# A gated delta-rule layer on Trainium2: the output chain and second merge of a unit spread over two steps, the gate projection in another bank

## Chip, cores and metric

The kernel runs on all 8 cores of one Trainium2 chip. Each core computes 128 of the 1024 output rows (its own tile) of a four-part network and the 128 rows of the other half of its sequence as context; the cores exchange nothing. The metric is the device time of the slowest core, in microseconds (us).

## What is computed

The input x (4 sequences of 256 rows by 256) passes through ternary feed-forward, softmax attention, ternary feed-forward, FP4 feed-forward, the linear attention layer, and FP4 feed-forward. Only the linear layer is changed. Cut to what matters:

```python
mixed = silu(causal_conv4(x @ W_qkv.T))            # q, k: 16 heads of 128; v: 32 heads of 128
z = x @ W_z.T
beta, g = sigmoid(x @ W_b.T), -exp(A_log) * softplus(x @ W_a.T + dt_bias)
q, k = l2norm(q) * DK**-0.5, l2norm(k)
decay = exp(gc_i - gc_j) * tril                     # gc: cumulative sum of g in a chunk
A = -(k_beta @ k.T * decay) * strict
Tm = inverse(I - A)
u, kcd = Tm @ v_beta, Tm @ (k_beta * exp(gc))
v_new = u - kcd @ S
out = (q * exp(gc)) @ S + (q @ k.T * decay) @ v_new
S = S * exp(g_last) + (k * exp(g_last - gc)).T @ v_new
y = (out * rsqrt(mean(out**2) + eps) * norm_w * silu(z)) @ W_out.T
```

## The kernel before

The linear layer is worked off in 16 units, one key head with its two value heads each, with chunks as long as a tile (128 rows, tiles OTHER and OWN). A unit passes through three stages.

Front (class Front): `proj` (L862) multiplies the normalized input by the unit's q, k and v weights into banks 0 and 1 (two channel blocks each, the pairs 0 and 1); `taps` (ACT, L931) scales the last tap into cv, `conv` (DVE, L975) adds the other three, shifts 1 to 3, from the same banks; `tanh` and `silu` (L944, L983, L985) follow. `zproj` (L913) projects the gate z into bank 1, which the convolutions must have left, `tanhz` (L964) and `gatez` (L1007) turn it into zg. `squares` (L891), `kturn` (L886) and `vturn` (L903) write bank 3 (sums of squares of the l2 norms, k and v turned into rows), `clamp`, `small`, `powers`, `ktoken` and `vtoken` (L992, L999, L1038, L949, L956) take them from there. `decays` (L872, L875) builds the decays in bank 2, `decay` (ACT, L939) takes their exponential, `gram` (L920, L922) multiplies k and q in bank 2, and `systems` (DVE, L1021, L1025) makes the unit's four triangular systems and its attention matrix.

Middle: the systems of two units go to memory and come back as 16x16 diagonal blocks, which POOL inverts in four pieces (class Diagonals: `invert` L1116 and L1119, `spread` L1150). Three merges (levels 4, 5, 6; class Middle) put 16-wide inverses together to 128: `merge_z` (PE, L1202 at level 4, L1206), `mask_z` (DVE, L1262 or L1267), `merge_w` (PE, L1220 at level 4, L1225, L1230), `keep_inv` (ACT, L1242, L1247, L1252), each waiting for the one ahead.

Back: `solve_other` (L1286), `scale_vs` (L1345), `new_state` (L1293), `keep_state` (L1350), `read_state` (L1301), `right_side` and `scale_qs` (DVE, L1384 and L1393, which writes qse), `solve_own` (L1309), `scale_v` (ACT, L1357), `attend` (L1318), `out1` (DVE, L1404), then the output chain: `out_squares` (ACT, L1366), `variance` (DVE, L1409), `root` (POOL, L1425), `normal` (DVE, L1417), `turn_out` (PE, L1328, bank 3), `keep_onT` (ACT, L1376), `out_proj` (PE, L1337).

The order on each engine is written out by hand: `tensor_unit`, `scalar_unit`, `vector_unit` and `gpsimd_unit` list what step i of the unit loop does. In a step stand the front of unit i (f0) and of unit i-1 (f1), the merges of units i-5 (m5) and i-6 (m6), and the back of units i-6, i-7 and i-8 (b6, b7, b8), so steps 8 to 15 have all parts, steps 0 to 4 the front alone. `transfers` does the same for the loads on SP. Behind step 16 the functions `tensor_last` and the like work off units 11 to 15, with 13 and 15 in a second lane (banks 0 to 2). Engines meet by semaphores: each method waits for the counters that it lists and counts up its own. An engine takes its instructions in order, so a wait holds all behind it.

## Time and profile before

| | |
|---|---|
| median of 3 runs | 517.0 us (512.94 to 517.41) |
| the profiled execution | 515.78 us |
| its span, slowest core (core 1) | 514.0 us, granted clock 0.820 |
| spans of the 8 cores | 501.1 to 514.0 us, clock 0.820 to 0.846 |
| PE busy, share of the span | 385.4 us, 75% |
| DVE, ACT, POOL busy | 303.8, 223.3, 167.4 us |

The span runs from the first to the last instruction of a core; the execution's own time is 1.8 us more. PE is TensorE (PEld its weight loads), DVE VectorE, ACT ScalarE, POOL GpSimd. Arrows in a row mean "waited for". The clock is the share of full speed (2.4 GHz) that was granted to TensorE.

### The profile page before, as it was taken

To read this page: it belongs to the slowest core of one execution; us is meant where nothing else is said; L and a number is where in the kernel's file an instruction comes from. 1 tells how busy PE (TensorE), PEld (TensorE's weight loads), DVE (VectorE), ACT (ScalarE), POOL (GpSimd) and SP (SyncE) were. 2 spreads that over 40 slices of the span, in tenths; PEclk is the share of its full clock that TensorE was granted. 3 is DMA by queue.
4 is the path that set the end of the run, shared out by engine and by line. 5 is a ranking of instruction groups with operands and counts; after the bars stand their busy time and mean duration, and the time that the engine had idled before them with its cause. 6 is when DMAs were issued, how large, how long until landed. Compare 5 with 4: busy or idle time off the path is not lost.

```text
span 514.0 us, 10783 instructions; the slowest of 8 cores (501.1 to 514.0 us)
## 1 busy us (share of the span) xinstructions
PE 385.4 (75%) x4126; PEld 299.5 (58%) x4126; DVE 303.8 (59%) x822; ACT 223.3 (43%) x577; POOL 167.4 (33%) x365
## 2 busy tenths in 40 slices
PE   0376875848573688867997898889888978897955
PEld 0265554636352466656776686667666756675734
DVE  2878799957643567665466557656766554223132
ACT  2421544633234143333544655565556544446232
POOL 3204014010406022554524527337255273161020
PEclk9997776768785678785887989899999897678586
DMA  7791000000000024433242143323422112103000
GB/s 227 211 257 55 0 2 0 2 0 1 0 1 1 18 68 125 123 54 89 61 101 85 18 115 104 62 71 104 109 83 66 49 43 42 50 11 73 23 1 11
DMA packets 47555, 32.32 MB, mean 63 GB/s; under 512 B 28176, under 2 KB 39952, under 8 KB 47504
## 3 DMA queue, kind: packets, MB, share of 16 engines
q1 hardware_dynamic: 46736, 29.07, 21.3%
q0 software_dynamic: 624, 2.23, 1.6%
q8 instruction: 33, 0.54, 0.4%
q10 hardware_dynamic: 144, 0.33, 0.2%
q14 instruction: 18, 0.15, 0.1%
HBM read 26.06 MB, written 5.57 MB: 62 GB/s over the span
## 4 chain that ended last, share of the span: by engine, by line
PE 41%; DVE 16%; ACT 8%; issue 6%; POOL 4%; DMA 2%; SPq 0%; ACTq 0%; DVEq 0%; POOLq 0%
PE bank L862 9%; DVE cod L975 5%; PE bank L913 3%; ACT arena L1242 3%; PE bank L1220 2%; PE bank L1225 2%; PE bank L891 2%; PE bank L1286 2%; PE bank L1206 2%; PE bank L1337 2%; PE bank L1293 2%; PE bank L549 2%; ACT arena L1366 2%; PE bank L536 2%; DVE arena L1267 1%
## 5 line engine op out<-in xcount | busy, mean ns | idle before, releaser
L975 DVE SCALAR_TENSOR_TENSOR cod<-bank,taps,cod 128x128 f32<-128x128 f32 x192 | 73.6, 442 | 25.6 <-ACT cod L931 25.2
L862 PE MATMUL bank<-xnT,w_mix 128*128 128x256 f32 (+1 forms) x256 | 63.4, 412 | 0.0
L862 PEld LDWEIGHTS bank<-xnT,w_mix 128*128 128x128 f32 x256 | 53.2, 236 | 7.9 <-issue 0.3
L913 PE MATMUL bank<-w_z,xnT 128*128 128x256 f32 x64 | 26.6, 558 | 26.5 <-DVE cod L975 26.5
L931 ACT ACTIVATE cod<-bank,taps 128x128 f32<-128x128 f32 (+1 forms) x64 | 24.4, 446 | 34.6 <-PE bank L862 18.1
L1033 POOL TENSOR_TENSOR hid<-softmax_space 128x384 f32<-128x384 f32 x16 | 18.2, 1138 | 51.0 <-DVE softmax_space L983 42.1
L913 PEld LDWEIGHTS bank<-w_z,xnT 128*128 128x128 f32 x64 | 15.2, 261 | 30.6 <-issue 28.6
L1119 POOL TENSOR_TENSOR tern<-tern,arena 64x14 f32<-64x14 f32 (+6 forms) x112 | 29.3, 261 | 8.8
L1116 POOL TENSOR_TENSOR arena<-tern 64x14 f32<-64x14 f32 (+6 forms) x112 | 28.7, 256 | 7.7
L1425 POOL TENSOR_TENSOR softmax_space<-softmax_space,power 128x2 f32<-128x2 f32 x16 | 11.1, 696 | 60.3 <-DVE softmax_space L1409 60.2
L1267 DVE COPY arena<-bank 32x128 f32<-32x128 f32 (+1 forms) x48 | 16.1, 336 | 22.6 <-PE bank L1206 21.4
L1242 ACT ACTIVATE arena<-bank 32x256 f32<-32x256 f32 x64 | 24.0, 375 | 11.1 <-PE bank L1220 9.9
L377 POOL TENSOR_SCALAR rstd<-mv 128x1 f32<-128x1 f32 x11 | 2.4, 218 | 74.6 <-DVE mv L353 74.6
L388 PE MATMUL bank<-consts,xn 128*128 128x128 f32 x22 | 5.0, 361 | 25.8 <-DVE xn L363 25.8
L1206 PE MATMUL bank<-arena 32*32 32x32 f32 (+1 forms) x384 | 20.6, 220 | 4.6 <-ACT arena L1242 4.0
L1038 POOL TENSOR_TENSOR softmax_space<-softmax_space,power 128x2 f32<-128x2 f32 x16 | 11.2, 702 | 37.8 <-DVE softmax_space L992 37.7
L1206 PEld LDWEIGHTS bank<-arena 32*32 32x32 f32 (+1 forms) x384 | 16.7, 131 | 11.1 <-ACT arena L1242 7.3
L964 ACT ACTIVATE hid<-bank 128x256 f32<-128x256 f32 x16 | 6.2, 384 | 37.0 <-PE bank L913 37.0
L1384 DVE SCALAR_TENSOR_TENSOR rhs<-bank,heads,softmax_space 128x128 f32<-128x128 f32 x28 | 8.5, 347 | 21.6 <-PE bank L1301 21.3
L1225 PEld LDWEIGHTS bank<-arena 32*32 32x32 f32 (+1 forms) x384 | 16.1, 130 | 8.6 <-issue 5.3
L1247 ACT ACTIVATE arena<-bank 32x128 f32<-32x128 f32 (+1 forms) x48 | 14.3, 299 | 14.9 <-PE bank L1225 9.4
L1409 DVE SCALAR_TENSOR_TENSOR softmax_space<-softmax_space 128x2 f32<-128x2 f32 x16 | 2.6, 160 | 30.8 <-ACT arena L1366 30.7
(243 smaller groups left out, 1017.4 us busy)
## 6 DMA issues: line engine op xcount, KB each, us to landing
w_mix<-in_w_mix SPq DMA_DIRECT2D x16, 512.0 KB, 4.2
w_z<-in_w_z SPq DMA_DIRECT2D x16, 256.0 KB, 2.7
w_out<-in_w_out SPq DMA_DIRECT2D x16, 256.0 KB, 3.1
systems<-arena SPq DMA_DIRECT2D x16, 256.0 KB, 4.5
arena<-in_w_up SPq DMA_DIRECT2D x1, 1024.0 KB, 9.5
arena<-in_w_gate SPq DMA_DIRECT2D x1, 1024.0 KB, 12.2
arena<-in_w_down SPq DMA_DIRECT2D x1, 1024.0 KB, 16.7
arena<-in_up POOLq DMA_DIRECT2D x1, 1024.0 KB, 15.3
```

Source lines behind the costliest of these rows:

```text
L862: mm = pe.matmul(bank[pair][:, j * T + first:(j + 1) * T], w_mix[u % 2][:, k, c * P:(c + 1) * P], xnT[:, k, first:T], start=(k == 0), stop ...
L913: mm = pe.matmul(bank[1][:, 0:256], xnT[:, k, OWN * P:(OWN + 1) * P], w_z[u % 2][:, k, :], start=(k == 0), stop=(k == DC - 1))
L931: act.activation(cv[:, dst], bank[c // 2][:, src], ACT.Copy, scale=taps[:, u, c, TAPS - 1:TAPS]).then_inc(s["tap"], 1)
L975: dve.scalar_tensor_tensor(cv[:, dst], bank[c // 2][:, src], taps[:, u, c, TAPS - 1 - shift:TAPS - shift], cv[:, dst], ALU.mult, ALU.add). ...
L1033: pool.tensor_tensor(sq[:, :], kq[self.r][:, :], kq[self.r][:, :], ALU.mult).then_inc(s["sq"], 1)
L1116: finished(pool.tensor_tensor(step, a[:, j * SMALL + j + 1:(j + 1) * SMALL].unsqueeze(2).to_broadcast(shape), xi[:, j, 0:j].unsqueeze(1).t ...
L1119: finished(pool.tensor_tensor(xi[:, j + 1:, 0:j], xi[:, j + 1:, 0:j], step, ALU.add))
L1206: mm = pe.matmul(bank[self.z_bank][odd, at], system[even, odd], self.inv[even, g, 1, h, even], start=True, stop=True)
L1225: mm = pe.matmul(bank[self.w_bank][even, q * w:(q + 1) * w], z[odd, q, :], invT[odd, odd], start=True, stop=True)
L1242: act.activation(self.inv[rows, :, :, :, rows].rearrange("p g k h c -> p (g k h) c"), bank[self.w_bank][rows, 0:8 * 2 * w].rearrange("p (n ...
L1247: act.activation(self.inv[even, :, 0, :, odd], bank[self.w_bank][even, 0:4 * w].rearrange("p (g h c) -> p g h c", g=2, h=2), ACT.Copy)\
L1267: dve.tensor_copy(zm[self.lane][level][odd, :, :], z[odd, :, :]).then_inc(self.s["zm"], 1)
```

## The change

The parts of a unit are placed anew. `proj` and `taps` and `conv` are split into pair 0 and pair 1. Proj's first half needs only the third shift of pair 0. `zproj` writes bank 2 and stands behind proj; so `decays` waits for gatez. merge_w 5, attend, merge_z 6 and turn_out move from the end of a step behind proj of the next one, out_squares and keep_onT with them (keep_onT and turn_out belong to b8 now, where they belonged to b7). `squares` takes over kturn's waits on bank 3, the one for keep_onT with the unit of the same step. `tanh` is done in the unit's own step. merge_z at level 4 waits for the masks of the unit before, and merge_w 4 for its inverse. On POOL powers moves behind own_decay. In the tail the same shift leads to a new list: unit 13's merges stand ahead of unit 12's, and the out_proj of units 12 and 13 between the merges of 14 and 15.

```diff
+SYSTEM_LAG, LAST_LAG = 1, 8
 UNIT_STEPS = NK + 1
...
@@ -847,26 +847,26 @@
                 def __init__(self, u):
                     self.u, self.r = u, u % RING
 
-                def proj(self, pe):
-                    u = self.u
-                    pe.wait_ge(s_wmix[u % 2], 16 * (u // 2 + 1))
-
-                    pe.wait_ge(s["conv"], 12 * u)
-                    for pair in range(2):
-                        if pair:
-                            pe.wait_ge(s["zg"], u)
-                        for j in range(2):
-                            c = 2 * pair + j
-                            first = QFIRST if c == 0 else 0
-                            for k in range(DC):
-                                mm = pe.matmul(bank[pair][:, j * T + first:(j + 1) * T],
-                                               w_mix[u % 2][:, k, c * P:(c + 1) * P], xnT[:, k, first:T],
-                                               start=(k == 0), stop=(k == DC - 1))
-                        mm.then_inc(s["proj"], 1)
+                def proj(self, pe, pair):
+                    u = self.u
+                    if pair == 0:
+                        pe.wait_ge(s_wmix[u % 2], 16 * (u // 2 + 1))
+
+                    if u:
+                        pe.wait_ge(s["conv"], 12 * u - 2 * (1 - pair))
+                    for j in range(2):
+                        c = 2 * pair + j
+                        first = QFIRST if c == 0 else 0
+                        for k in range(DC):
+                            mm = pe.matmul(bank[pair][:, j * T + first:(j + 1) * T],
+                                           w_mix[u % 2][:, k, c * P:(c + 1) * P], xnT[:, k, first:T],
+                                           start=(k == 0), stop=(k == DC - 1))
+                    mm.then_inc(s["proj"], 1)
 
                 def decays(self, pe):
                     u = self.u
                     pe.wait_ge(s["att"], u)
+                    pe.wait_ge(s["zg"], min(u + 2, NK))
                     pe.wait_ge(s_rows[u % 2], 16 * (u // 2 + 1))
 
                     pe.matmul(bank[2][:, :], identb[:, :], maskb[:, :].unsqueeze(1).to_broadcast([P, 4, P]),
@@ -880,13 +880,15 @@
                     u = self.u
                     pe.wait_ge(s["mix"], 2 * u + 1)
 
+                    pe.transpose(bank[3][:, 0:P], kq[self.r][:, 0:P], ident).then_inc(s["kturn"], 1)
+
+                def squares(self, pe):
+                    u = self.u
+                    pe.wait_ge(s["sq"], u + 1)
+
                     pe.wait_ge(s["nv"], 2 * u)
-                    if u >= OUT_LAG - SYSTEM_LAG + 1:
-                        pe.wait_ge(s["onT"], u - (OUT_LAG - SYSTEM_LAG))
-                    pe.transpose(bank[3][:, 0:P], kq[self.r][:, 0:P], ident).then_inc(s["kturn"], 1)
-
-                def squares(self, pe):
-                    pe.wait_ge(s["sq"], self.u + 1)
+                    if u >= LAST_LAG - SYSTEM_LAG:
+                        pe.wait_ge(s["onT"], u - (LAST_LAG - SYSTEM_LAG) + 1)
                     for i in range(3):
                         mm = pe.matmul(bank[3][:, 256 + i:257 + i], sq[:, i * P:(i + 1) * P], ones[:, 0:1],
                                        start=True, stop=True)
@@ -908,9 +910,10 @@
                     u = self.u
                     pe.wait_ge(s_wz[u % 2], 16 * (u // 2 + 1))
 
-                    pe.wait_ge(s["conv"], 12 * u + 12)
+                    if u >= 2:
+                        pe.wait_ge(s["att"], u - 1)
                     for k in range(DC):
-                        mm = pe.matmul(bank[1][:, 0:256], xnT[:, k, OWN * P:(OWN + 1) * P], w_z[u % 2][:, k, :],
+                        mm = pe.matmul(bank[2][:, 0:256], xnT[:, k, OWN * P:(OWN + 1) * P], w_z[u % 2][:, k, :],
                                        start=(k == 0), stop=(k == DC - 1))
                     mm.then_inc(s["z"], 1)
 
@@ -922,10 +925,10 @@
                     pe.matmul(bank[2][:, 2 * P:4 * P], m[:, P:2 * P], m[:, P:3 * P], start=True, stop=True)\
                         .then_inc(s["gram"], 1)
 
-                def taps(self, act):
+                def taps(self, act, pair):
                     u = self.u
                     act.wait_ge(s["mix"], 2 * u)
-                    for c in range(4):
+                    for c in (2 * pair, 2 * pair + 1):
                         dst, src = channels(c)
                         act.wait_ge(s["proj"], 2 * u + c // 2 + 1)
                         act.activation(cv[:, dst], bank[c // 2][:, src], ACT.Copy,
@@ -961,11 +964,11 @@
                     u = self.u
                     act.wait_ge(s["z"], u + 1)
                     act.wait_ge(s["zg"], u)
-                    act.activation(thz[:, :], bank[1][:, 0:256], ACT.Tanh, scale=0.5).then_inc(s["tanhz"], 1)
-
-                def conv(self, dve, shift):
-                    u = self.u
-                    for c in range(4):
+                    act.activation(thz[:, :], bank[2][:, 0:256], ACT.Tanh, scale=0.5).then_inc(s["tanhz"], 1)
+
+                def conv(self, dve, shift, pair):
+                    u = self.u
+                    for c in (2 * pair, 2 * pair + 1):
                         if shift == 1:
 
                             dve.wait_ge(s["tap"], 4 * u + c // 2 * 2 + 2)
@@ -1004,7 +1007,7 @@
 
                 def gatez(self, dve):
                     dve.wait_ge(s["tanhz"], self.u + 1)
-                    dve.scalar_tensor_tensor(zg[self.r][:, :], thz[:, :], 1.0, bank[1][:, 0:256],
+                    dve.scalar_tensor_tensor(zg[self.r][:, :], thz[:, :], 1.0, bank[2][:, 0:256],
                                              ALU.add, ALU.mult).then_inc(s["zg"], 1)
 
                 def systems(self, dve):
@@ -1193,7 +1196,10 @@
                             pe.wait_ge(s["zg"], NK)
                             pe.wait_ge(s["att"], NK)
 
-                    pe.wait_ge(self.s["inv"], INV_COPIES * self.k + INV_BEFORE[level])
+                    if level == FIRST_LEVEL:
+                        pe.wait_ge(self.s["zm"], ZM_COPIES * self.k)
+                    else:
+                        pe.wait_ge(self.s["inv"], INV_COPIES * self.k + INV_BEFORE[level])
                     for q in range(4):
                         system, at = sysT[u % RING][:, q, :], slice(q * w, (q + 1) * w)
                         g, h = divmod(q, 2)
@@ -1210,6 +1216,9 @@
                 def merge_w(self, pe, level):
                     u, w, z = self.u, 2 ** level, zm[self.lane][level]
                     pe.wait_ge(self.s["zm"], ZM_COPIES * self.k + ZM_BEFORE[level] + ZM_PER_LEVEL[level])
+                    if level == FIRST_LEVEL:
+
+                        pe.wait_ge(self.s["inv"], INV_COPIES * self.k)
                     for q in range(4):
                         g, h = divmod(q, 2)
                         if level == FIRST_LEVEL:
@@ -1323,7 +1332,7 @@
                     u = self.u
                     pe.wait_ge(self.s["on"], 2 * self.k + 2)
 
-                    pe.wait_ge(s["nv"], 2 * min(u + OUT_LAG - SYSTEM_LAG + 1, NK))
+                    pe.wait_ge(s["nv"], 2 * min(u + LAST_LAG - SYSTEM_LAG, NK))
                     for h in range(2):
                         mm = pe.transpose(bank[self.turn][:, h * P:(h + 1) * P], on[self.lane][:, h, :], ident)
...
@@ -1439,49 +1448,52 @@
...
                 if f0:
-                    f0.proj(pe)
+                    f0.proj(pe, 0)
+                if m6:
+                    m6.merge_w(pe, 5)
+                if b7:
+                    b7.attend(pe)
+                if f0:
+                    f0.proj(pe, 1)
+                    f0.zproj(pe)
...
             def vector_unit(dve, i):
...
+                if f0:
+                    f0.conv(dve, 1, 0)
+                    f0.conv(dve, 1, 1)
+                    f0.gatez(dve)
...
             def gpsimd_unit(pool, i):
...
                 if d4:
                     d4.invert(pool, 2)
-                if f1:
-                    f1.powers(pool)
-                if d4:
                     d4.invert(pool, 3)
                 if b7:
                     b7.root(pool)
                 if f1:
                     f1.own_decay(pool)
+                    f1.powers(pool)
...
             def tensor_last(pe):
+                middle[11].merge_w(pe, 5)
+                back[10].attend(pe)
+                middle[13].merge_z(pe, 4)
+                middle[11].merge_z(pe, 6)
+                back[9].turn_out(pe)
+                middle[13].merge_w(pe, 4)
                 middle[11].merge_w(pe, 6)
                 middle[12].merge_z(pe, 4)
...
```

On PE in a full step of the unit loop, from the last row of merge_w 5 (L1230) to squares (L891). In the names, xnT is the layer's input, w_mix and w_z weights, arena the systems and inverses, hid the squares. Before:

```order
L1230 MATMUL bank<-arena 32x32
L913 MATMUL bank<-w_z,xnT 128x256 x2
L1318 MATMUL bank<-vna,arena 128x128 x2
L1206 MATMUL bank<-arena 64x64 x4
L1328 MATMUL bank<-consts,on 128x128 x2
L862 MATMUL bank<-xnT,w_mix 128x132 x2
L862 MATMUL bank<-xnT,w_mix 128x256 x6
L1225 MATMUL bank<-arena 64x64 x4
L872 MATMUL bank<-maskb,identb 128x512
L875 MATMUL bank<-low_sign 128x128 x4
L891 MATMUL bank<-ones,hid 128x1 x3
```

Now (L1239 is merge_w 5, L1327 attend, L861 proj, L916 zproj, L1212 merge_z 6, L1337 turn_out, L893 squares, L1234 merge_w 6, L1295 solve_other):

```order
L1239 MATMUL bank<-arena 32x32
L1327 MATMUL bank<-vna,arena 128x128 x2
L861 MATMUL bank<-xnT,w_mix 128x256 x4
L916 MATMUL bank<-w_z,xnT 128x256 x2
L1212 MATMUL bank<-arena 64x64 x4
L1337 MATMUL bank<-consts,on 128x128 x2
L893 MATMUL bank<-ones,hid 128x1 x3
L1234 MATMUL bank<-arena 64x64 x4
L872 MATMUL bank<-maskb,identb 128x512
L875 MATMUL bank<-low_sign 128x128 x4
L1295 MATMUL bank<-softmax_space,arena 128x128 x2
```

The z projection stood behind merge_w 5 and now stands behind proj; attend moved between proj's halves; turn_out stood ahead of proj, and now only zproj and merge_z 6 are between proj and it; squares stood behind decays and now directly follows turn_out.

On ACT at the same place, from scale_v (L1357) over the step's border to decay (L939). Before:

```order
L1357 ACTIVATE vna<-bank,softmax_space 128x128 x2
L1247 ACTIVATE arena<-bank 32x2x2x32 x2
L1252 ACTIVATE arena<-bank 32x2x2x32
L964 ACTIVATE hid<-bank 128x256
L1376 ACTIVATE onT<-bank,normw 128x256
L944 ACTIVATE cod_1<-cod_0 128x896
L931 ACTIVATE cod_0<-bank,taps 128x128
L931 ACTIVATE cod_0<-bank,taps 128x256 x3
L1247 ACTIVATE arena<-bank 64x2x2x64
L939 ACTIVATE act_s<-bank 128x512
```

Now, from scale_v (L1366) to decay (L942):

```order
L1366 ACTIVATE vna<-bank,softmax_space 128x128 x2
L934 ACTIVATE cod_0<-bank,taps 128x128
L934 ACTIVATE cod_0<-bank,taps 128x256
L1256 ACTIVATE arena<-bank 32x2x2x32 x2
L1261 ACTIVATE arena<-bank 32x2x2x32
L934 ACTIVATE cod_0<-bank,taps 128x256 x2
L967 ACTIVATE hid<-bank 128x256
L1375 ACTIVATE arena,softmax_space<-osb 128x128 x2
L1385 ACTIVATE onT<-bank,normw 128x256
L1256 ACTIVATE arena<-bank 64x2x2x64
L942 ACTIVATE act_s<-bank 128x512
```

keep_inv 5 (L1256 with L1261) moved between the pairs of taps (L934); tanhz (L967), out_squares (L1375) and keep_onT (L1385) follow each other directly behind the second pair, ahead of keep_inv 6 and decay; tanh left this place.

## Rows read from the trace of the kernel before

**Rows 1.** The chain that ended last, from the page: shares of the span by engine.
```profile
PE 41%; DVE 16%; ACT 8%; issue 6%; POOL 4%; DMA 2%; SPq 0%; ACTq 0%; DVEq 0%; POOLq 0%
```

**Rows 2.** Stretches, core 1: us; PE, PEld, DVE, ACT, POOL busy; granted clock; DMA share, GB/s.
```profile
242.00:299.00 57.00, 51.00 (x649) 41.04 (x648) 32.85 (x100) 27.73 (x80) 23.78 (x58) 0.83 0.30 76
299.00:419.00 120.00, 106.59 (x1522) 84.40 (x1521) 78.73 (x240) 68.26 (x198) 56.07 (x136) 0.97 0.30 81
...
436.00:497.00 61.00, 50.69 (x741) 39.53 (x739) 15.96 (x54) 26.27 (x88) 13.71 (x37) 0.73 0.13 33
```

**Rows 3.** Steps 9 and 10 of the unit loop as stretches, core 1, same columns.
```profile
298.80:315.40 16.60, 14.70 (x218) 11.70 (x218) 11.02 (x35) 9.63 (x29) 6.91 (x16) 1.00 0.24 69
315.40:333.40 18.00, 16.22 (x218) 12.91 (x217) 10.98 (x34) 9.64 (x29) 9.22 (x24) 0.91 0.37 102
```

**Rows 4.** Waits of PE, core 1, 299 to 419 us: total us, times, longest.
```profile
PE bank L913 <- DVE cod L975: 8.4, 7, 1.2
PE bank L1309 <- DVE qse L1393: 3.2, 7, 0.8
PE bank L1206 <- ACT arena L1242: 1.2, 7, 0.2
```

**Rows 5.** Timeline of PE, core 1: first proj of steps 6 and 15.
```profile
242.60 0.81 PE L862 MATMUL bank<-xnT,w_mix 128*128 128x132 f32 x2
...
401.18 1.05 PE L862 MATMUL bank<-xnT,w_mix 128*128 128x132 f32 x6
```

**Rows 6.** Single microseconds of PE, core 1: length, busy, clock, DMA.
```profile
396.00:397.00 1.00, 0.09 (x9) 1.00 0.13 15
...
398.00:399.00 1.00, 1.00 (x4) 0.50 0.22 19
```

**Rows 7.** Timeline of the step that starts at 349.77, core 1: start, us, what.
```profile
349.97 0.47 ACT L1376 ACTIVATE onT<-bank,normw 128x256 f32<-128x256 f32 x1 [1.22 <-PE bank L1328]
...
352.51 1.47 ACT L931 ACTIVATE cod<-bank,taps 128x128 f32<-128x128 f32 x4 [1.23 <-DVE tern L985]
...
354.26 0.60 ACT L939 ACTIVATE act_s<-bank 128x512 f32<-128x512 f32 x1
...
355.63 0.63 ACT L1345 ACTIVATE vs<-bank,softmax_space 128x128 f32<-128x128 f32 x2 [0.78 <-PE bank L1286]
...
358.83 0.60 PE L903 MATMUL bank<-consts,tern 128*128 128x128 f32 x4
...
359.57 0.31 ACT L1366 ACTIVATE arena<-osb 128x128 f32<-128x128 f32 x1
...
359.97 1.13 PE L1337 MATMUL bank<-w_out,onT 128*128 128x256 f32 x4
...
360.43 0.84 ACT L956 ACTIVATE softmax_space<-bank,softmax_space 128x256 f32<-128x256 f32 x2
...
360.87 0.61 DVE L1384 SCALAR_TENSOR_TENSOR rhs<-bank,heads,softmax_space 128x128 f32<-128x128 f32 x2 [0.27 <-issue]
...
361.40 0.41 DVE L1393 TENSOR_TENSOR qse<-bank,heads 128x256 f32<-128x256 f32 x1
...
364.15 1.10 PE L913 MATMUL bank<-w_z,xnT 128*128 128x256 f32 x4 [1.19 <-DVE cod L975]
...
365.29 0.38 ACT L964 ACTIVATE hid<-bank 128x256 f32<-128x256 f32 x1 [1.32 <-PE bank L913]
...
365.63 0.67 PE L1206 MATMUL bank<-arena 64*64 64x64 f32 x8
```

**Rows 8.** The front, core 1: timeline rows, and one front step as a stretch.
```profile
200.09 2.05 PE L913 MATMUL bank<-w_z,xnT 128*128 128x256 f32 x4 [2.19 <-DVE cod L975]
...
229.80 1.04 POOL L1150 TENSOR_TENSOR arena<-arena,consts 128x512 f32<-128x512 f32 x1 [4.79 <-DMA arena<-inverses]
...
231.67 0.83 PE L891 MATMUL bank<-ones,hid 128*128 128x1 f32 x6 [2.29 <-POOL hid L1033]
...
199.94:210.50 10.56, 8.37 (x40) 6.69 (x40) 7.90 (x25) 4.40 (x10) 2.60 (x3) 0.82 0.38 102
```

280 lines of the change are left out of this document (151 added, 129 removed).

## The prediction

> **What bounds the kernel now.** I read the cores first, then the chain that ended last [rows 1], the stretches of core 1, which ended last [rows 2], two single steps of the unit loop [rows 3], who waited for whom on PE [rows 4], and the timeline of one step and of the front.
>
> The chain gives PE 41% of the span, more than DVE, ACT and POOL together [rows 1]. Nearly all of this concerns the linear layer (from about 167 us to 497 us). Its full loop, from the first proj of step 6 to that of step 15, goes from 242.60 to 401.18 [rows 5]: 158.6 us for nine steps, 17.6 us each. An undisturbed step takes 16.6 us, in which PE is busy 14.70, DVE 11.02 and ACT 9.63 [rows 3]. So PE is the bound with some 2 us of holes. In 299 to 419 us the holes are named [rows 4]: the z projection (L913) waits for the last convolution taps on DVE, 8.4 us in 7 waits; solve_own (L1309) waits for qse, 3.2 us; merge_z 5 (L1206) waits for keep_inv 4, 1.2 us. That is 12.8 us in seven steps, 1.8 a step.
>
> The holes have a second price. PE was busy for 0.09 us in 396 to 397, and behind it the granted clock fell from 1.00 to 0.50, that is from 2.4 to 1.2 GHz [rows 6]. A step with such a fall took 18.0 us [rows 3]. Nine steps of 16.6 us would be 149.4 us, so core 1, the one that sets the time, spent 9.2 us above that, most of it in steps 6 to 8 (clock 0.83 in 242 to 299 against 0.97 in 299 to 419 [rows 2]).
>
> **The change, part by part.**
>
> *No operation is added or taken away.* Every matmul, copy and convolution stays; what moves is order, two banks, and waits. So PE's 14.7 us a step stays, and a step is 14.7 plus its new holes.
>
> *z projection to bank 2, straight behind proj.* Its wait for the convolutions goes (1.2 us a step). It now waits for the systems of the step before, which end earlier. What it holds up: decays(f1) must wait for gatez(f0), and DVE now does gatez between the first and second tap. In a full step gatez is done before PE is there (worked out below), so 0 there.
>
> *attend, merge_w 5 and merge_z 6 moved behind proj.* They waited for scale_v, mask_z 5 and keep_inv 5 with little work between. Now proj's first half (about 1.3 of its 3.2 us) and more lies between: the wait is hidden, and what hides it is PE's own work. merge_z 5 comes behind out_proj, about 1 us of cover for keep_inv 4: its 0.17 us a step goes. Systems stand ahead of qse on DVE, but the third taps have moved ahead of both, out of the end of the step. Counted back from the end of a step of 16.0 us: solve_own is 0.7, merge_z 5, out_proj and vturn are 2.1 together (from vturn's start at 358.83 to out_proj's end at 361.10, without the 0.17 of waiting), so read_state ends near 13.3, right_side and scale_qs (0.61 and 0.41) bring qse to 14.4, and PE reaches solve_own at 15.2 [rows 7]. Its 0.45 us goes too, with 0.8 us to spare.
>
> *The new wait: squares behind keep_onT.* Squares shares bank 3 with turn_out, so it waits until ACT has emptied turn_out(b8). Count from the end of proj's second half. PE then has the z projection (about 0.95 until the next can start, of the 1.10 in the row), merge_z 6 (0.6 of 0.67) and turn_out (0.35 of 0.44), and is ready at 1.9. ACT has the second pair of taps, which end at 0.8; tanhz starts when z is there, at 1.05, and takes 0.38; out_squares takes 0.86 (its start at 359.57 to the next instruction at 360.43); keep_onT takes 0.47 [rows 7]. With 0.1 for the handovers that is 2.9. PE waits 1.0 us. Behind squares stand merge_w 6, decays and the whole state chain, so this is on the path. gatez (0.4) is done at 1.9, far ahead of decays, which comes at 4.2.
>
> *A small second one at new_state.* When decays is done ACT needs decay (0.60) and scale_vs (0.63) [rows 7], 1.25 us with the handover, and PE has solve_other, merge_z 4 and kturn, 1.0 us. That leaves 0.3 us. Gram, which stood there before, is now behind new_state.
>
> So a full step is 14.7 + 1.0 + 0.3 = 16.0 us at full clock, against 16.6. Bounds of the new holes: 0 if the out chain is done sooner than I count (step 14.7), and 2.1 if DVE is late as well by the same measure as today (step 16.8). I take 1.3, since its terms all have rows. Nine steps by 0.6 us: 5.4 us.
>
> *The clock.* The two old holes, 0.8 and 1.2 us, lay within 3 us of each other; the largest new one is 1.0 us with the next one 3 us behind it. I expect most falls in the loop to go: 9.2 us are there on core 1, I take 6 (between 0 and 9).
>
> *The front, steps 0 to 5.* Here proj of a unit waited for the z projection of the one before, which at low clock took 2.05 us behind the last tap [rows 8]. Now proj's first half only waits for the third tap of its pair and for vturn, which waits for clamp: 0.9 instead of 2.9 us behind. But DVE's second taps wait for gatez, behind proj, z projection and tanhz. At full clock DVE sets the step: 7.9 us busy [rows 8], 0.8 of waiting for the first pair of taps, and some 0.7 around gatez, 9.4 us. At half clock it is PE and the chain behind it: 0.9, proj 5.8, the second taps' scaling 0.8, z projection with tanhz and gatez 2.1 behind that, the second and third taps 2.4, together 12.0. That stands against 10.6 as traced (from the end of one unit's last tap to the next one's, partly at either clock, 0.82 on average [rows 8]). I take 0 for steps 1 to 5 (bounds +5 and −5) and 1.5 us gained in step 0, where no vturn stands ahead. In step 5 the POOL waited for the first inverses until 229.80 and PE's squares for POOL until 231.67 [rows 8]. The systems of unit 1 come later in their step by 1 to 1.5 us, so this comes no earlier; merge_w 5 and merge_z 6 of unit 0 leave the step (about 1.1 us). Together I take 1.5 us for the whole front, no more.
>
> *Step 16 and the tail.* Step 16 loses its wait for a late silu, and 1.9 us of its PE work (merge_w 5, attend, merge_z 6) goes to the tail. There it starts a serial chain for unit 11: merge_w 5, keep_inv 5, merge_z 6, mask, merge_w 6. Unit 13's merges, moved ahead of it, fill part. By step 16 at about 12.6 us and 3.0 us to merge_w 6, it is there at 15.6 us, where it took 17.3. The rest of the tail has 50.69 us of PE work in 61 us at clock 0.73 [rows 2], mostly at low clock, and the order in pairs changes little. I take 2 us (bounds −3 and +6).
>
> *DMA.* w_z is asked for earlier (its signal comes sooner), the store and load of inverses too, since both invert pieces now follow square at once; the three others keep their places within a step. All have a step or more of slack; 0.
>
> *Sum.* 5.4 + 6 + 1.5 + 2 = 14.9 us off the profiled execution's own 515.8 us (span 514.0 and 1.8 around it): 500.9. That execution is 1.2 us under the median of 517.0, so I state 502.0.
>
> On the clock, the page TensorE: Matmul & The Clock Gate of the Trainium skill, section Part 4: PE-mode transpose, says that transposes do not count as busy TensorE work for the clock in the way matmuls do. This speaks against the change: turn_out, a pair of transposes, now stands directly ahead of the new hole, and the first half of the step behind it has kturn and small matmuls. By that rule the falls would stay, and the clock's 6 us would be 0 (508). The row before does not settle it: the fall came behind a pure hole. I give it a rival of its own, priced from rows.
>
> **The rivals.**
> 1. *The falls stay.* Hole, turn_out, squares (one column each) and the 64-wide merges stand together, and the clock falls once a step. A step with one fall was 18.0 against 16.6 us, 1.4 us [rows 3]. Nine of 17.4 us are 156.6, against 158.6: 2.0 + 1.5 + 2 gained, so 510.3 and on the median's footing 511.5. For: the clock of 0.83 in steps 6 to 8 says that falls are common. Against: those falls follow the largest holes, 2 us and more within 3 us.
> 2. *Slower: the gate of z holds DVE up at low clock.* Once the clock is low, proj, attend and z projection take twice as long, about 10 us from the step's start; gatez, four second taps, the third taps, systems, right_side and qse follow in DVE's order and end near 17.6 us, so solve_own makes PE wait, which keeps the clock low. A step is then 18.5 us: nine are 166.5, 8 us more than now, and front steps at 12 us add 5.5. That gives about 527. It decides from the point where qse comes later than out_proj and merge_z 5 end. Against: in the row of the step DVE has over 5 us of idle time, and the mean clock from 299 to 419 is 0.97 [rows 2, 3].
> 3. *All holes go.* If ACT does out_squares before z is there, squares never waits: nine steps of 14.8 us, 133 us, 25.4 less: about 488. For: out1 is ready early. Against: tanhz stands ahead of it in ACT's order.
>
> **How the numbers follow.** A measurement of this kernel can tell about 1% (5 us) from no change. Forecast 0.66, falls stay 0.15, slower 0.07, all holes go 0.12. Forecast's own range 495 to 509. The full range reaches over rival 1 and part of 3: 493 to 514. Faster by over 1% (under 511.8): 0.62 + 0.12 + 0.07 of the divided rival 1, 0.81. Within 1%: 0.12. Slower: 0.07.
>
> **What would show it.** Right: loop steps near 16.0 us; no wait of the z projection for a convolution; squares waiting some 1.0 us for keep_onT (ACT) in each full step; clock of 242 to 299 above 0.9 on the slowest core; front steps of 10 to 12 us; merge_w 6 of unit 11 about 15 us behind the start of step 16. Wrong: waits of PE for DVE's qse or of decays for gatez in the loop; a clock that falls in most loop steps; steps over 16.6 us.

## The result and the profile after

The changed kernel took 493.5 us (median of 5 runs, 486.85 to 494.76), the kernel before 517.4 us beside it (512.94 to 519.58). The ratio is 0.949, with a 95% interval of 0.942 to 0.956: faster by 5%. The ratio leaves out two of the five executions of the changed kernel, in which the cores of one die ran at a lower granted clock, and so lies a little below 493.5 over 517.4. The prediction of 502.0 us had the sign right and the size too small; times 517.4 the ratio gives 491 us, below its range of 493 to 514.

The profiled execution took 489.6 us with a span of 487.8, against 515.8 and 514.0. Core 3 ended last. The chain that ended last, by engine, against [rows 1]:

```profile
PE 47%; ACT 9%; DVE 9%; issue 7%; POOL 4%; ACTq 0%; DVEq 0%; POOLq 0%
```

DVE's share went from 16 to 9%, PE's from 41 to 47%. The first proj of steps 0, 6 and 15, in PE's timeline of core 3 (start, length), against [rows 5]:

```profile
167.43 5.75 PE L861 MATMUL bank<-xnT,w_mix 128*128 128x132 f32 x16
...
233.93 2.96 PE L861 MATMUL bank<-xnT,w_mix 128*128 128x132 f32 x8
...
381.08 1.48 PE L861 MATMUL bank<-xnT,w_mix 128*128 128x132 f32 x8
```

The 26.2 us between the two slowest cores fall into three stretches. Before, core 1 had 75.2 us from step 0 to 6, 158.6 us from step 6 to 15 and 112.8 us behind that; core 3 after has 66.5, 147.2 and 106.7. That is 8.7, 11.4 and 6.1 us. What lies ahead of step 0 is unchanged (167.4 us).

The loop as a whole, a clear step (step 12, one without a fall of the clock) and the next one, as windows of core 3 with the columns of [rows 2, 3]:

```profile
233.93:381.08 147.15, 140.41 (x1933) 110.42 (x1929) 102.10 (x302) 86.81 (x247) 74.20 (x181) 0.91 0.32 84
332.46:347.86 15.40, 14.64 (x219) 11.59 (x218) 11.06 (x35) 9.64 (x29) 8.42 (x20) 1.00 0.38 95
347.86:364.49 16.63, 15.96 (x219) 12.80 (x217) 11.61 (x35) 9.78 (x29) 6.94 (x17) 0.90 0.33 94
```

and the loop of the kernel before on its slowest core, core 1, read in the same way:

```profile
242.60:401.18 158.58, 141.09 (x1935) 112.60 (x1935) 99.54 (x303) 84.73 (x246) 72.14 (x175) 0.92 0.32 84
```

Length less PE's busy time is the holes: 17.5 us before, 6.7 after. PE's busy time less nine steps at full clock (9 x 14.70 and 9 x 14.64) is what the low clock added: 8.8 us before, 8.7 after. So between these two cores the loop's whole gain is holes, and the clock gave nothing back.

Core 1 was an exception in this execution of the kernel before: its loop took 158.6 us, that of the seven others 152.9 to 154.0. Core 4 before and now, read in the same way:

```profile
239.19:392.89 153.70, 132.96 (x1936) 106.05 (x1935) 102.24 (x303) 84.48 (x246) 72.79 (x177) 0.98 0.33 86
...
233.49:380.57 147.08, 140.33 (x1932) 110.14 (x1929) 101.32 (x302) 86.80 (x247) 75.26 (x183) 0.91 0.31 84
```

Here the holes went from 20.7 to 6.8 us, but PE's busy time rose from 133.0 to 140.3 us for the same work. By medians over the eight cores the loop gained 6.5 us: the holes shrank by 12.5 us and the low clock took some 6 us of that back. The granted clock of the loop was 0.92 on core 1 and 0.97 to 0.98 on the others; now it is 0.89 to 0.92 on all. Counting steps with a mean granted clock under 0.97, there were two or three of nine before (five on core 1), and there are seven now (eight on core 7).

The waits of PE in 300 to 420 us, against [rows 4], show the holes that are left:

```profile
PE bank L893 <- ACT onT L1385: 5.3, 7, 1.2
PE bank L1295 <- ACT arena L1256: 0.8, 1, 0.8
PE bank L1327 <- ACT vna L1366: 0.4, 2, 0.2
```

The waits for the convolution, qse and keep_inv 4 are gone. The new one is squares behind keep_onT: 0.68 us in a clear step, where 1.0 was predicted. In that step's timeline, from the end of proj on:

```profile
336.52 1.03 PE L916 MATMUL bank<-w_z,xnT 128*128 128x256 f32 x4
336.79 0.84 ACT L934 ACTIVATE cod<-bank,taps 128x256 f32<-128x256 f32 x2 [0.94 <-PE bank L861]
...
337.59 0.39 ACT L967 ACTIVATE hid<-bank 128x256 f32<-128x256 f32 x1
...
337.87 0.30 ACT L1375 ACTIVATE arena<-osb 128x128 f32<-128x128 f32 x1
...
338.09 0.44 PE L1337 MATMUL bank<-consts,on 128*128 128x128 f32 x2
...
338.60 0.46 ACT L1385 ACTIVATE onT<-bank,normw 128x256 f32<-128x256 f32 x1
...
339.20 0.80 PE L893 MATMUL bank<-ones,hid 128*128 128x1 f32 x6 [0.68 <-ACT onT L1385]
```

The order is as forecast, but out_squares starts 0.28 us behind tanhz's start and takes 0.73, where 0.38 and 0.86 were used. PE is ready 2.0 us behind the start of the z projection and goes on at 2.7; the forecast had 1.9 and 2.9.

The clock falls in most steps. Single microseconds of PE in the step behind (length, busy, clock, DMA), against [rows 6]:

```profile
355.00:356.00 1.00, 1.00 (x13) 1.00 0.98 389
356.00:357.00 1.00, 1.00 (x7) 0.87 0.34 135
357.00:358.00 1.00, 1.00 (x32) 0.50 0.00 0
358.00:359.00 1.00, 1.00 (x23) 0.50 0.00 0
359.00:360.00 1.00, 1.00 (x5) 0.50 0.00 0
360.00:361.00 1.00, 1.00 (x57) 0.93 0.06 16
```

PE is busy throughout these microseconds, and the granted clock still goes from 2.4 to 1.2 GHz. The last wait ahead of the fall is the one at squares, which had ended some 2 us earlier:

```profile
354.59 0.80 PE L893 MATMUL bank<-ones,hid 128*128 128x1 f32 x6 [0.67 <-ACT onT L1385]
```

Between that wait and the fall PE had done squares, merge_w 6 and the decays. Seven of core 3's nine loop steps are of this kind, 16.6 to 16.9 us against 15.4 or less for a clear one.

The front, as timeline rows and one step of core 3, against [rows 8]:

```profile
185.87 3.21 PE L861 MATMUL bank<-xnT,w_mix 128*128 128x132 f32 x16
...
188.91 1.03 PE L916 MATMUL bank<-w_z,xnT 128*128 128x256 f32 x4
...
191.77 0.38 PE L872 MATMUL bank<-maskb,identb 128*128 128x512 bf16 x1 [1.26 <-issue]
```
```profile
185.87:195.45 9.58, 7.89 (x43) 6.51 (x41) 8.50 (x28) 5.01 (x11) 2.82 (x4) 0.87 0.37 113
```

From step 0 to 6, PE's busy time is 50.4 us on core 3, where it was 56.8 on core 1 for the same work (granted clock 0.81 and 0.75): 6.4 of the 8.7 us gained there are clock, the other 2.3 holes.

The step shown is 9.6 us with DVE busy for 8.5. The projection of z now takes 1.03 us at full clock ahead of the step's middle, where it took 2.05 at low clock at its end. The decays do wait for gatez here (the row with 1.26, whose releaser the view doesn't name; gatez ends at 191.66), but DVE, not PE, is the bound.

### The profile page after: what moved, and what is told of

It is laid out like the page before. It is cut to its first block, busy times and chain, and to the rows that moved or that the text cites. A ratio compares the mean times of both kernels' runs of the same rounds, so it can differ in the third digit from the quotient of the medians.

```text
span 487.8 us, 10805 instructions; the slowest of 8 cores (481.2 to 487.8 us)
## 1 busy us (share of the span) xinstructions
PE 377.4 (77%) x4126; PEld 291.0 (60%) x4126; DVE 307.2 (63%) x822; ACT 224.7 (46%) x577; POOL 168.3 (34%) x365
## 4 chain that ended last, share of the span: by engine, by line
PE 47%; ACT 9%; DVE 9%; issue 7%; POOL 4%; ACTq 0%; DVEq 0%; POOLq 0%
PE bank L861 10%; PE bank L1346 4%; PE bank L1302 3%; PE bank L1234 3%; PE bank L1310 3%; PE bank L1229 2%; PE bank L893 2%; PE bank L1295 2%; PE bank L925 2%; PE bank L1327 2%; PE bank L1318 2%; ACT arena L1375 2%; PE bank L536 2%; PE bank L549 2%; PE bank L1212 2%
## 5 line engine op out<-in xcount | busy, mean ns | idle before, releaser
L861 PE MATMUL bank<-xnT,w_mix 128*128 128x256 f32 (+1 forms) x256 | 59.1, 383 | 3.5 <-DVE cod L978 3.5
L861 PEld LDWEIGHTS bank<-xnT,w_mix 128*128 128x128 f32 x256 | 46.6, 213 | 8.8 <-issue 4.2
L934 ACT ACTIVATE cod<-bank,taps 128x128 f32<-128x128 f32 (+1 forms) x64 | 24.9, 445 | 32.7 <-PE bank L861 17.6
L1434 POOL TENSOR_TENSOR softmax_space<-softmax_space,power 128x2 f32<-128x2 f32 x16 | 11.1, 696 | 69.6 <-DVE softmax_space L1418 69.4
L1256 ACT ACTIVATE arena<-bank 32x128 f32<-32x128 f32 (+1 forms) x48 | 14.4, 300 | 29.7 <-PE bank L1234 22.1
L388 PE MATMUL bank<-consts,xn 128*128 128x128 f32 x22 | 5.8, 407 | 26.2 <-DVE xn L363 26.2
L893 PE MATMUL bank<-ones,hid 128*128 128x1 f32 x96 | 13.9, 260 | 13.8 <-POOL hid L1036 7.2
L893 PEld LDWEIGHTS bank<-ones,hid 128*128 128x128 f32 x96 | 13.3, 208 | 16.9 <-issue 8.5
L1024 DVE SCALAR_TENSOR_TENSOR arena<-bank,softmax_space,act_s 128x128 f32<-128x128 f32 x64 | 18.0, 344 | 6.9 <-PE bank L925 6.2
L1212 PEld LDWEIGHTS bank<-arena 32*32 32x32 f32 (+1 forms) x384 | 14.4, 121 | 11.2 <-issue 7.8
L536 PE MATMUL bank<-xh,tern 128*128 128x256 f16 x64 | 17.4, 309 | 3.7 <-DVE tern L2084 2.6
L474 POOL TENSOR_TENSOR cod<-arena,half 128x2048 bf16<-128x2048 f32 x2 | 7.3, 3638 | 37.4 <-issue 37.4
L1212 PE MATMUL bank<-arena 32*32 32x32 f32 (+1 forms) x384 | 18.5, 210 | 1.9 <-ACT arena L1251 1.5
L1234 PE MATMUL bank<-arena 32*32 32x32 f32 (+1 forms) x384 | 18.7, 210 | 1.3 <-DVE arena L1276 1.1
```

Source lines behind the costliest of these rows:

```text
L536: mm = pe.matmul(ps[:, j * W:(j + 1) * W], w[:, k, e * P:(e + 1) * P], part[:, k, columns(n)], start=(k == 0 and part is xh), stop=(k == D ...
L861: mm = pe.matmul(bank[pair][:, j * T + first:(j + 1) * T], w_mix[u % 2][:, k, c * P:(c + 1) * P], xnT[:, k, first:T], start=(k == 0), stop ...
L893: mm = pe.matmul(bank[3][:, 256 + i:257 + i], sq[:, i * P:(i + 1) * P], ones[:, 0:1], start=True, stop=True)
L934: act.activation(cv[:, dst], bank[c // 2][:, src], ACT.Copy, scale=taps[:, u, c, TAPS - 1:TAPS]).then_inc(s["tap"], 1)
L1024: dve.scalar_tensor_tensor(sysT[r][:, q, :], bank[2][:, t * 256:t * 256 + P], factor[r][:, GCN, t, h:h + 1], dec[:, q, :], ALU.mult, ALU.m ...
L1212: mm = pe.matmul(bank[self.z_bank][odd, at], system[even, odd], self.inv[even, g, 1, h, even], start=True, stop=True)
```

## The experiments

Each kernel ran beside the kernel before on its chip. In the table, front, loop and rest are medians over the cores of one profiled execution (first proj of step 0 to that of step 6, to that of step 15, to the end); the last column is how many of the nine loop steps took over 16.0 us, over the cores. In the kernel before, a step without a fall of the clock took 16.6 us itself, so there the column is no count of falls.

| kernel | us | ratio (95%) | front | loop | rest | over 16.0 |
|---|---|---|---|---|---|---|
| before | 517.4 | 1 | 73.8 | 153.6 | 112.8 | 9 |
| changed | 493.5 | 0.949 (0.942–0.956) | 65.4 | 147.2 | 106.3 | 6–7 |
| z_back | 506.6 | 0.982 (0.977–0.988) | 72.0 | 156.2 | 105.1 | 8–9 |
| z_alone | 552.5 | 1.071 (1.065–1.077) | 81.0 | 181.4 | 116.2 | 9 |
| z_alone_clamp | 542.7 | 1.051 (1.047–1.056) | 72.0 | 180.5 | 116.1 | 9 |
| z_alone_turn | 532.3 | 1.032 (1.025–1.040) | 71.5 | 167.8 | 112.8 | 9 |
| tail_old | 494.0 | 0.957 (0.951–0.963) | 65.0 | 146.5 | 112.1 | 6–7 |
| tail_outproj | 491.5 | 0.952 (0.949–0.956) | 64.4 | 145.9 | 109.1 | 6–7 |
| squares_late | 483.9 | 0.938 (0.934–0.943) | 64.2 | 143.9 | 102.7 | 5–6 |
| osq_early | 488.9 | 0.947 (0.941–0.952) | 64.7 | 147.0 | 106.0 | 6–7 |
| both | 482.7 | 0.935 (0.930–0.939) | 64.8 | 144.0 | 102.4 | 5–6 |
| turn_early | 481.9 | 0.933 (0.928–0.938) | 64.5 | 142.1 | 103.0 | 5–6 |
| dense_with_hole | 491.9 | 0.954 (0.950–0.957) | 65.7 | 148.1 | 106.3 | 3–7 |
| dense_between | 478.9 | 0.927 (0.922–0.932) | 64.8 | 140.0 | 102.0 | 2–4 |

### Where the front's gain is from: the gate projection

z_back, an edit of the changed kernel, puts the projection of z back:

```diff
                     f0.proj(pe, 1)
-                    f0.zproj(pe)
...
                     b6.solve_own(pe)
+                if f0:
+                    f0.zproj(pe)
```

It is in bank 1 again, behind the last convolution; tanhz and gatez go back too.

> The changed kernel with the z projection alone put back: bank 1, at the end of the step behind the last convolution, tanhz at ACT's end, gatez ahead of silu, no wait of decays for gatez. Theory (the z projection was the link that held the units of the front apart): front steps 1 to 5 go back from 8.3-10.9 us to 10.5-11.5 us, and full steps gain a hole of 1.0 us or more ahead of the z projection; 493 us becomes 505 to 512. Rival (the gain of the front came from splitting proj, taps and conv in pairs and from tanh in the unit's own step): front steps stay under 10 us and the time stays under 500 us.

The front went from 65.4 to 72.0 us, 6.6 of the 8.4 that the change gained there, and the time lay in the expected range. The loop rose as well, by 9, though not by the hole that was expected ahead of the z projection: PE has one group less ahead of squares, and the hole there grew to 1.2 us. PE's waits in 280 to 380 us, core 3:

```profile
PE bank L894 <- ACT onT L1385: 6.0, 5, 1.2
```

z_alone is the other half: the kernel before with that move and nothing else.

```diff
                     f0.proj(pe)
+                    f0.zproj(pe)
...
-                if f0:
-                    f0.zproj(pe)
                 if b6:
                     b6.attend(pe)
```

> The kernel before with the z projection alone moved: bank 2, straight behind proj, tanhz behind the taps, gatez behind the first convolution taps, decays waiting for it. Theory: the front steps gain 1 to 2 us each (from 10.6-11.3 to 9-10), as the z projection leaves the chain; in full steps the hole of 1.2 us goes but decays now waits some 1.8 us for gatez, so the loop is no faster: 517 us becomes 505 to 515. Rival (order and splitting carry the front): front steps stay within 0.3 us and the whole is 517 to 522 us.

It was 7% slower than before, where 505 to 515 us had been expected. Its loop rose by 27.8 us (medians), 11.6 of it holes and 16.2 PE's busy time, at a granted clock of 0.87 instead of 0.97. PE's waits in 290 to 370 us (four steps), core 3, and one step's turn and projection:

```profile
PE bank L1328 <- DVE on L1417: 6.9, 4, 1.7
PE bank L871 <- issue: 3.1, 4, 0.9
```
```profile
306.35 0.44 PE L1328 MATMUL bank<-consts,on 128*128 128x128 f32 x2 [1.72 <-DVE on L1417]
306.63 4.89 PE L860 MATMUL bank<-xnT,w_mix 128*128 128x132 f32 x16
311.36 1.03 PE L913 MATMUL bank<-w_z,xnT 128*128 128x256 f32 x4
```

At its old place the z projection had filled the time in which turn_out waits for the output chain. Without it turn_out waits 1.7 us a step, and decays, now behind the gate's product in bank 2, 0.9. In the step shown the clock falls behind the wait, and proj takes 4.89 us instead of 3.21. Two kernels take these apart. z_alone_clamp moves DVE's clamp and the mask of merge 4 away from behind gatez:

```diff
                     f0.gatez(dve)
-                if f1:
-                    f1.clamp(dve)
-                if m5:
-                    m5.mask_z(dve, 4)
-                if f0:
                     f0.conv(dve, 2)
+                if f1:
+                    f1.clamp(dve)
+                if m5:
+                    m5.mask_z(dve, 4)
```

> The kernel before with only the gate projection moved (the run that took 552 us), and now the clamp of the softmax and the mask of merge 4 of VectorE moved from directly behind the gate's product to behind the second convolution. Theory (VectorE is held at the clamp, in front of work that the next projection waits for): the hold goes, the steps of 0 to 6 come down from 80.8 us to 66-74, those of the loop from 20-21 to 16-19, and the time from 552 to 505-535. Rival (the slowdown comes from TensorE's order itself, the decays waiting for the gate's product behind the second bank): time stays within 2% of 552.

The theory held for the front (81.0 to 72.0) and failed for the loop (181.4 to 180.5). z_alone_turn adds half of the change's first part, a turn that stands in the next step:

```diff
                     f0.zproj(pe)
+                if b8:
+                    b8.turn_out(pe)
...
-                if b7:
-                    b7.turn_out(pe)
```

> The run before (gate projection moved alone, clamp behind the second convolution: 542.7 us, its loop 181 us with steps of 20 to 21) and one more move: the turn of the output no longer ends the step but stands behind both projections of the next one, and ScalarE's copy of it behind the gate's tanh. In the run before, TensorE waits 1.7 us a step at that turn (PE bank L1328 <- DVE on L1417: 6.9, 4, 1.7), which the gate projection used to cover; the clock falls there, and the projection behind it takes 5.5 us instead of 3.2. Theory (the moved gate projection needs the output chain to be spread over two steps): the wait at the turn goes, the loop comes down from 181 to 150-165 us and the time from 543 to 510-530. Rival (the steps are long for the order of the other engines in the kernel before): the loop stays above 172 us and the time above 533.

The wait at the turn went and the loop came down to 167.8 us, but not to 165 or less on all cores, and the time of 532 lay just above the expected range. The rest stands in one row of PE's waits in 290 to 370 us, core 3:

```profile
PE bank L871 <- issue: 6.4, 4, 1.6
```

The decays wait 1.6 us a step. They need gatez, which needs ACT's tanhz and stands behind the first convolution (in one step gatez ended at 319.48 and the decays started at 319.58). In the changed kernel merge_z 6, turn_out, squares and merge_w 6 stand between the z projection and the decays, and there is no such wait in the loop; in squares_late below, where only merge_z 6 and turn_out are left between them, it is 0.4 us. So in the loop the gate projection's move pays only with the other two: the output chain spread over two steps, and PE work ahead of the decays. The loop with all this added to z_alone and nothing else was not run.

This doesn't explain the front, where no output chain runs. Without the z projection's move the other parts of the change gave a front of 72.0 us (z_back), and the move without them, once the clamp was out of its way, 72.0 and 71.5 (z_alone_clamp, z_alone_turn), against 73.8 before: some 2 us each, and 8.4 together. Which of the others the move needs there (proj, taps and conv in pairs, tanh in the unit's own step) was not tried.

### Where the last stretch's gain is from: the tail's order

tail_old is the changed kernel with the order of before behind the loop, on all engines.

> The changed kernel with the tail's order of before: units 12 and 13 in pairs, 12 first, the output projections of 12 and 13 where they stood; only the four pieces that had moved from step 16 (merge_w 5 and merge_z 6 of unit 11, attend of 10, turn_out of 9, with their copies) stand at its head. Theory (unit 13 run ahead of 12 takes merges off the tail's chain, 8.5 us between merge_w 6 of unit 11 and the layer's end): 5 to 8 us slower than the changed kernel, 498 to 502 us. Rival (the tail gained by its clock and by what was moved, not by the order): within 2 us of it, 492 to 496 us.

The rest went back from 106.3 to 112.1 us, nearly all of the change's 6.5. The whole time of 494.0 us lay in the rival's range and not in the expected one. By the ratios the kernel is 0.8% slower than the changed one (0.957 against 0.949), less than the two intervals can tell apart; the run's front and loop were 1.1 us shorter. So the stretch shows the order's gain, and the time doesn't. tail_outproj puts back only the two out-projections:

```diff
                 middle[14].merge_z(pe, 5)
-                back[12].out_proj(pe)
                 middle[15].merge_z(pe, 5)
+                back[12].out_proj(pe)
                 middle[14].merge_w(pe, 5)
-                back[13].out_proj(pe)
...
                 middle[15].merge_z(pe, 6)
+                back[13].out_proj(pe)
```

> The changed kernel with the out-projection of units 12 and 13 put back behind both merges of 14 and 15 in the last part, while the rest of the new order there (13 ahead of 12) stays. Putting the whole old order back cost 5.3 us of the stretch behind the last projection (106.8 to 112.1). Theory: the out-projection fills TensorE's waits for the masks and carries most of it: the stretch is 110-112 us. Rival: the order of the two units carries it, and the stretch stays at 107-108 us. In both the loop is unchanged (147) and the time within 1% of 493.5.

The rest was 109.1, between the two ranges that were expected: 2.8 of the 5.8 are these two matmul groups between the merges; the other 3 lie in the rest of the order, which was not split further.

They don't work by filling waits. From merge_w 6 of unit 11 to the last out_proj, core 1 before and core 3 of the changed kernel as windows:

```profile
435.18:497.24 62.06, 51.75 (x746) 40.35 (x746) 16.35 (x55) 26.75 (x89) 13.71 (x37) 0.73 0.13 33
...
417.76:471.33 53.57, 44.74 (x658) 33.23 (x650) 15.61 (x52) 25.35 (x84) 13.48 (x37) 0.82 0.13 31
```

Of the 8.5 us only 1.5 are holes. PE's busy time went down by 7.0, of which 1.2 are matmuls of unit 13 that now stand ahead of this stretch; the remaining 5.8 come with the higher clock. By medians over the cores the granted clock of this stretch was 0.72 before, 0.74 in tail_old, 0.79 in tail_outproj and 0.83 in the changed kernel, and the holes in the last three are 8.9, 8.7 and 8.7 us.

### Why the clock still falls: a hole, or a stretch of small matmuls

squares_late makes the hole smaller by giving PE work ahead of squares:

```diff
-                    f1.squares(pe)
+                    f1.decays(pe)
                 if m6:
                     m6.merge_w(pe, 6)
                 if f1:
-                    f1.decays(pe)
+                    f1.squares(pe)
```

> The changed kernel with TensorE's order behind turn_out changed from squares, merge_w 6, decays to decays, merge_w 6, squares. Theory (the clock falls because of the 0.7 us hole at squares): the hole is 0.3 us or less, falls become rare, full steps go from 16.6-16.9 to 15.0-15.4 us and the kernel gains 6 to 10 us. Rival (the clock falls because the whole stretch from turn_out to kturn is transposes, one-column and small matmuls, hole or no hole): a full step without a fall takes 15.0 us, but falls stay in most steps and the gain is 0 to 4 us.

The hole moved to the decays and shrank to 0.4 us; a clear step was 15.1 us, and the falls stayed in 5 or 6 of nine steps (16.4 to 16.6 us). By the ratios the gain is 1.1%, between the two that were expected. osq_early has ACT do out_squares between the two pairs of taps, ahead of tanhz:

```diff
                     m6.keep_inv(act, 5)
+                if b7:
+                    b7.out_squares(act)
                 if f0:
                     f0.taps(act, 1)
                     f0.tanhz(act)
-                if b7:
-                    b7.out_squares(act)
```

> The changed kernel with out_squares on ACT ahead of the second pair of taps, where ACT waited 0.9 us for proj. Theory (the weak stretch, not the hole, makes the clock fall): the hole at squares goes from 0.7 to about 0.3 us or less, steps without a fall take 15.0 us, falls stay in most steps, gain 0 to 4 us on 493. Rival (the hole): falls become rare, gain 6 to 10 us.

No step got shorter: 15.4 clear, 16.6 to 16.8 with a fall. The ratio, 0.947, is that of the changed kernel. The hole, expected at 0.3 us or less, stayed (core 0):

```profile
353.74 0.44 PE L1337 MATMUL bank<-consts,on 128*128 128x128 f32 x2
...
354.21 0.47 ACT L1385 ACTIVATE onT<-bank,normw 128x256 f32<-128x256 f32 x1 [0.59 <-PE bank L1337]
...
354.83 0.80 PE L893 MATMUL bank<-ones,hid 128*128 128x1 f32 x6 [0.66 <-ACT onT L1385]
```

ACT is now early and waits for turn_out itself. The hole is the way from turn_out over ACT's copy back to squares, whatever ACT did before; squares_late and turn_early (below), which put PE work between turn_out and squares, have no wait for that copy. Both edits together:

> Both edits, out_squares early on ACT and squares behind decays and merge_w 6 on PE. No hole over 0.4 us (decays waits for gatez) is left. Theory: a step without a fall takes 15.1 us as with squares moved alone, falls stay in two of three steps, and the time is that of squares moved alone, 482 to 487 us. Rival: falls go, 475 us.

They did what squares_late did alone. turn_early takes turn_out out of the dense end of the chain, with keep_onT behind keep_inv 5 on ACT:

```diff
                     m6.merge_w(pe, 5)
+                if b8:
+                    b8.turn_out(pe)
                 if b7:
                     b7.attend(pe)
...
-                if b8:
-                    b8.turn_out(pe)
                 if f1:
                     f1.squares(pe)
```

> The changed kernel with turn_out (two transposes) moved between merge_w 5 and attend, ahead of proj's second half, and keep_onT on ACT behind keep_inv 5. The hole at squares goes to 0 (nothing to wait for but POOL's square), and the stretch of transposes and small matmuls from merge_z 6 to kturn loses its transposes. Theory (length and weakness of that stretch decide on the clock): steps without a fall 14.8 to 15.1 us (decays still waits for gatez, 0.5 us at most), and falls in fewer than half of the steps: 478 to 484 us. Rival (nothing but holes counts): the same falls as with squares moved alone, 482 to 487 us.

Squares waits for nothing any more; what is late next is the mask of merge 6 (PE's waits in 280 to 380 us, core 3):

```profile
PE bank L1234 <- DVE arena L1276: 2.7, 6, 0.5
```

A clear step was 15.0 us, and still 5 or 6 of nine had a fall (16.2 to 16.5), where fewer than half had been expected. dense_between keeps this and puts the out-projection, PE's widest matmuls of that part of the step, among the small ones; it left its place behind vturn, and on ACT decay moves ahead of keep_inv 6:

```diff
                 if f1:
                     f1.squares(pe)
+                if f1:
+                    f1.decays(pe)
                 if m6:
                     m6.merge_w(pe, 6)
-                if f1:
-                    f1.decays(pe)
+                if b8:
+                    b8.out_proj(pe)
                 if b6:
                     b6.solve_other(pe)
```

> As turn_early, and TensorE's order behind merge_z 6 is squares, decays, merge_w 6, out_proj, solve_other, so that a dense matmul pair of 1 us stands in the weak stretch; decay stands ahead of keep_inv 6 on ACT, so new_state doesn't wait either. Theory: steps of 14.8 us and falls in few steps, 474 to 482 us. Rival (only holes count): no better than turn_early by more than 2 us.

It is the fastest kernel of the study: 478.9 us, 2.3% under the changed kernel by the ratios and 3.0 us under turn_early on the same chip (477.6 to 479.3 against 481.3 to 482.4). Steps over 16.0 us are left in 2 to 4 of nine. Its loop as a window on core 7, the slowest, and its waits in 270 to 370 us on core 3:

```profile
234.24:375.67 141.43, 136.12 (x1933) 108.41 (x1930) 103.91 (x302) 86.27 (x246) 76.17 (x181) 0.94 0.34 88
```
```profile
PE bank L1212 <- ACT arena L1251: 1.2, 7, 0.2
PE bank L1318 <- DVE qse L1402: 1.0, 3, 0.4
```

By medians over the cores PE is busy for 135.2 us in the loop instead of 140.4 with the same instructions, so 5.2 us of the 7.1 are clock and the rest holes; the loop's granted clock is 0.95 instead of 0.91. dense_with_hole asks if the dense group does this alone: the changed kernel with only

```diff
                     f1.decays(pe)
+                if b8:
+                    b8.out_proj(pe)
...
                     f1.vturn(pe)
-                if b8:
-                    b8.out_proj(pe)
```

> The changed kernel with one matmul group moved on TensorE: the out-projection of the unit before stands directly behind the decays instead of behind the turn of v; the hole ahead of the squares (0.7 us) and the order of everything else stay. Theory (the clock falls because of a stretch of small matmuls and turns without a dense one between them): the clock falls in fewer steps than the two or three of three of the changed kernel; clear steps stay near 15.4 us, the loop from step 6 to 15 goes from 147 to 141-144 and the time from 493.5 to 487-490. Rival (the falls follow the hole at the squares): falls in as many steps as in the changed kernel, steps of 16.6-16.9 us among those of 15.4, time within 1% of 493.5.

Both theories missed. The falls became fewer, in every second step, but each was worth 2.7 us instead of 1.2 to 1.5: steps of 15.7 and 18.4 us took turns. Loop and time stayed. Single microseconds of PE, core 3:

```profile
316.00:317.00 1.00, 0.93 (x10) 1.00 0.24 23
317.00:318.00 1.00, 0.40 (x4) 1.00 1.10 190
318.00:319.00 1.00, 1.00 (x12) 0.83 1.09 367
319.00:320.00 1.00, 1.00 (x7) 0.50 0.99 299
...
323.00:324.00 1.00, 1.00 (x35) 0.50 0.00 0
```

The fall comes within about 1 us of the hole at squares (317 to 318) and lasts past 324. By medians PE's busy time in the loop is 140.0 us, as in the changed kernel, and its holes are 8.1 instead of 6.8. So by the ratios a dense group with the hole left is worth nothing (0.954 against 0.949), the hole taken away with the small matmuls left together 1.1 to 1.7% (squares_late, turn_early), and both together 2.3%.

## Why the prediction was wrong, point by point

- **What bounds the kernel: right.** PE's chain, with the waits of [rows 4]; all three went, and nothing was added to PE's work (14.70 and 14.64 us in a clear step).
- **New holes of a full step: right in place, too large.** 1.0 at squares and 0.3 at new_state were forecast; 0.68 and none of the second came in the clear step, and 6.7 us in all nine steps where 11.7 were expected. Against the 17.5 us of holes before, this is 10.8 us, not 5.4. At squares ACT was 0.2 us sooner than counted and PE 0.1 later; the second was covered, as solve_other, merge_z 4 and kturn took 1.3 us where 1.0 was counted.
- **"I expect most falls in the loop to go": wrong.** The 6 us were 0 between the slowest cores (8.8 us of low clock before, 8.7 after), and on the typical core the low clock grew by some 6 us. The 9.2 us that the forecast drew on were core 1's: on the seven others PE was busy for 132.9 to 134.7 us in the loop, where nine clear steps are 132.3, so there was little to give back. And the mechanism of rival 1, a fall in almost every step, came true, at 16.6 to 16.9 us a step where the rival had counted 17.4. The rule on transposes in the Trainium skill's page TensorE: Matmul & The Clock Gate, Part 4: PE-mode transpose, had suggested it; the rows can't say if turn_out's transposes or the small matmuls behind it did it: turn_early moved these transposes away and the falls stayed.
- **That the loop's sum came out is luck.** 5.4 + 6 was forecast and 11.4 came, nearly all of it holes, and only because core 1, an exception, was the slowest before; the median core gained 6.5 us.
- **The front, "I take 0 for steps 1 to 5" and 1.5 in all: the step that failed and moved the time.** It gained 8.7 us (8.4 by medians). A half-clock step of 12.0 us was weighed against one of 9.4 at full clock, and nothing taken. The low clock lasts only a few us of each step (0.87 on average in the one shown), and steps 0 to 4 took 8.3 to 10.9 us, near the full-clock sum. z_back shows that 6.6 us of it hang on the z projection's move, together with parts of the change that were not told apart.
- **Step 16 and the tail, 2 us: too small.** 6.1 us came, just outside its bound of 6. merge_w 6 of unit 11 started 19.7 us behind the start of step 16, where 15.6 was forecast: step 16 took 16.4 us, not 12.6. Counted from the first proj of step 15 it starts at 36.7 us, where it had been 34.0, so 2.7 us were lost where a gain was forecast; from there to the last out_proj it took 53.6 us instead of 62.1. "The order in pairs changes little" was wrong: tail_old gave 5.8 back, and what the order changed was mostly the clock, which the forecast had left as it was.
- **Rival 2: not here, but real.** DVE's hold at gatez did not come in the loop. With the move and without the rest of the order the decays waited for it (0.9 to 1.6 us a step) and the kernel was 3 to 7% slower.
- **Rival 3**: its 488 us lay nearer than the forecast, by another way: the hole at squares stayed. Its condition was wrong too: in osq_early ACT did out_squares before z was there, and squares still waited 0.66 us.
- **DMA at 0: right**, as far as the waits show; none of PE's in 300 to 420 us ends with a transfer.

By terms: the loop 11.4 forecast and 11.4 measured, the front 1.5 and 8.7, the rest 2 and 6.1; that is 14.9 and 26.2.

## What to carry to other kernels

Price each stretch of a program by its own rows; a term set to 0 because two cases lie on both sides of today's time is a guess, not a middle, and the case that the clock is really in can be read from the trace. A matmul group that fills a wait for another engine holds up the order around it: moved alone it cost 7%, and with the rest of the change it carried 6.6 of the 8.4 us gained in the front. When the engine that bounds is nearly full, split its time into holes and low clock before and after a change, and on a typical core as well as on the slowest: here the holes went and the falls of the clock came in their place. Where PE waits for another engine's copy of its own result, what hides the way there and back is PE work put in between, and not an earlier start of that engine's other work.
